# Adding x and the last bias in place early, and adding the passed-through mixture terms in PSUM, in a fused decoder-layer and mixture kernel

## The edit

- `plus_bias(g)` adds b3 to `x_all` in place, once the first layer norm has read it, where a buffer `xb3` was written from it; `layer_output(g)` adds `x_all`. Most of the calls of `plus_bias` stand earlier in GpSimd's list.
- ScalarE's `passes(g)` computes only the relu term `pass_r`; the two activations to `pass_x` go. GpSimd's `add_passes(g)` is one addition, pass_r + xnew, where it was two.
- `finish(g)` has two more VectorE instructions: for each of the two tiles, acc += c46 * z4 in the PSUM bank, before the addition of `rest`.
- The lists of all engines and of the banks are put in another order. GpSimd begins with `clear_values(0)`, `zero_keys(1)` and `self_mask()` ahead of `scales("pre", 0)`, TensorE does `scores("S", 0)` ahead of `x_ctx_to_fm(1)`, the query bank of group 0 is no longer behind `kk` 0, and near the end `add_passes(3)` stands behind `scales("4", 6)` and the roots and shifts of group 7.

```diff
             def plus_bias(g):
-                pool.wait_ge(x_first, 16) if g == 0 else pool.wait_ge(tokens_loaded[g], 32)
+                pool.wait_ge(z_ready["pre"], g + 1)
...
-                again(pool, "xb3", g, xnew_ready)
-                nc.gpsimd.tensor_tensor(xb3(g), x_all[:, g], pairs(row("b3")), ALU.add).then_inc(xb3_ready, 1)
+                nc.gpsimd.tensor_tensor(x_all[:, g], x_all[:, g], pairs(row("b3")), ALU.add).then_inc(xb3_ready, 1)
...
             def layer_output(g):
...
-                nc.gpsimd.tensor_tensor(xnew(g), xnew(g), xb3(g), ALU.add).then_inc(xnew_ready, 1)
+                nc.gpsimd.tensor_tensor(xnew(g), xnew(g), x_all[:, g], ALU.add).then_inc(xnew_ready, 1)
...
             def add_passes(g):
...
-                nc.gpsimd.tensor_tensor(rest(g), pass_x(g), pass_r(g), ALU.add).then_inc(rest_step, 1)
-                pool.wait_ge(rest_step, g + 1)
-                nc.gpsimd.tensor_tensor(rest(g), rest(g), xnew(g), ALU.add).then_inc(rest_ready, 1)
+                pool.wait_ge(xnew_ready, g + 1)
+                nc.gpsimd.tensor_tensor(rest(g), pass_r(g), xnew(g), ALU.add).then_inc(rest_ready, 1)
...
-            scales("pre", 0)
-            self_mask()
             clear_values(0)
             zero_keys(1)
+            self_mask()
+            scales("pre", 0)
+            clear_values(1)
             scales("pre", 1)
             scales("pre", 2)
-            clear_values(1)
-            zero_keys(2)
...
             add_taps(4)
+            scales("4", 6)
+            roots("3", 7)
+            shifts("3", 7)
+            plus_bias(7)
             add_passes(3)
-            roots("3", 7)
-            plus_bias(7)
-            shifts("3", 7)
-            scales("4", 6)
             layer_output(7)
...
             def finish(g):
                 psum = spare("acc", g)
                 dve.wait_ge(acc_done, g + 1)
+                dve.wait_ge(cw_ready, g + 1)
+                for p in range(PAIRS):
+                    part = psum[:, p * P:(p + 1) * P]
+                    last = nc.vector.scalar_tensor_tensor(out=part, in0=z["4"](g)[:, p], scalar=c46(g)[:, p:p + 1], in1=part,
+                                                          op0=ALU.mult, op1=ALU.add)
+                last.then_inc(pass_step, 1)
+                dve.wait_ge(pass_step, g + 1)
                 dve.wait_ge(rest_ready, g + 1)
...
             def passes(g):
                 act.wait_ge(cw_ready, g + 1)
-                again(act, "pass", g, rest_step)
+                again(act, "pass", g, rest_ready)
                 for p in range(PAIRS):
-                    nc.scalar.activation(pass_x(g)[:, p], z["4"](g)[:, p], ACT.Copy, scale=c46(g)[:, p:p + 1])
                     last = nc.scalar.activation(pass_r(g)[:, p], z["4"](g)[:, p], ACT.Relu, scale=cw(g)[:, p, EXP + 3:EXP + 4])
                 last.then_inc(pass_ready, 1)
...
             project_v(0)
+            scores("S", 0)
             x_ctx_to_fm(1)
-            scores("S", 0)
...
```

More of the change, by code:

```diff
@@ L206, in program @@
         tapped_ready, conv_step, conv_ready = sem("tapped"), sem("conv_step"), sem("conv_r")
-        pass_ready, rest_step, rest_ready, out_ready = (sem(n) for n in ("pass_r", "rest_step", "rest_r", "out_r"))
+        pass_ready, pass_step, rest_ready, out_ready = (sem(n) for n in ("pass_r", "pass_step", "rest_r", "out_r"))
         def again(engine, of, g, *ends):
@@ L350, in _ @@
             spread_keys(5)
+            load_mix()
             spread_keys(6)
@@ L491, in residual_biases @@
                 pool.wait_ge(pool_res, 1)
-            scales("pre", 0)
-            self_mask()
             clear_values(0)
             zero_keys(1)
+            self_mask()
+            scales("pre", 0)
+            clear_values(1)
             scales("pre", 1)
             scales("pre", 2)
-            clear_values(1)
-            zero_keys(2)
             residual_biases()
[L502 to L505, removed]
             scales("pre", 3)
             scales("pre", 4)
+            residual_self(0)
+            zero_keys(2)
+            residual_self(1)
+            clear_values(2)
+            plus_bias(0)
             scales("pre", 5)
-            scales("pre", 6)
-            scales("pre", 7)
+            zero_keys(3)
+            residual_self(2)
             roots("S", 0)
             shifts("S", 0)
-            residual_self(2)
+            scales("pre", 6)
+            plus_bias(1)
             clear_values(3)
+            scales("pre", 7)
+            residual_self(3)
             roots("S", 1)
+            plus_bias(2)
+            residual("C", "S", row("g1"), res1_b[:], 0)
             shifts("S", 1)
-            plus_bias(0)
-            residual_self(3)
-            residual("C", "S", row("g1"), res1_b[:], 0)
             residual_self(4)
             roots("S", 2)
-            plus_bias(1)
             roots("C", 0)
+            shifts("S", 2)
             shifts("C", 0)
-            shifts("S", 2)
+            clear_taps()
             roots("S", 3)
@@ L529, in _ @@
             residual_self(5)
+            roots("C", 1)
+            roots("S", 4)
+            shifts("C", 1)
             residual("C", "S", row("g1"), res1_b[:], 2)
-            roots("C", 1)
-            shifts("C", 1)
-            residual_self(6)
[L534 to L539, removed]
+            residual("3", "C", row("g2"), res2_b[:], 0)
+            residual("3", "C", row("g2"), res2_b[:], 1)
+            roots("C", 2)
+            shifts("S", 4)
+            roots("3", 0)
+            residual_self(6)
             shifts("3", 0)
-            residual("3", "C", row("g2"), res2_b[:], 1)
             shifts("C", 2)
@@ L544, in _ @@
             roots("S", 5)
+            scales("4", 0)
             shifts("S", 5)
-            scales("4", 0)
+            residual_self(7)
+            plus_bias(3)
             roots("3", 1)
-            residual_self(7)
             residual("C", "S", row("g1"), res1_b[:], 3)
             residual("C", "S", row("g1"), res1_b[:], 4)
+            residual("3", "C", row("g2"), res2_b[:], 2)
             shifts("3", 1)
+            plus_bias(4)
+            plus_bias(5)
             roots("C", 3)
+            shifts("C", 3)
             roots("S", 6)
-            residual("3", "C", row("g2"), res2_b[:], 2)
+            layer_output(1)
+            add_taps(0)
             shifts("S", 6)
[L556 to L559, removed]
+            residual("C", "S", row("g1"), res1_b[:], 5)
+            roots("3", 2)
+            plus_bias(6)
             scales("4", 1)
-            residual("3", "C", row("g2"), res2_b[:], 3)
-            roots("3", 2)
-            add_passes(0)
+            weigh_hidden(0)
             shifts("3", 2)
-            residual("C", "S", row("g1"), res1_b[:], 5)
+            residual("C", "S", row("g1"), res1_b[:], 6)
             layer_output(2)
-            plus_bias(3)
-            plus_bias(4)
-            residual("C", "S", row("g1"), res1_b[:], 6)
             roots("C", 4)
             roots("S", 7)
-            weigh_hidden(0)
-            shifts("C", 4)
+            scales("4", 2)
             shifts("S", 7)
-            scales("4", 2)
-            add_passes(1)
             add_taps(1)
             weigh_hidden(1)
-            residual("3", "C", row("g2"), res2_b[:], 4)
+            add_passes(0)
+            residual("3", "C", row("g2"), res2_b[:], 3)
             roots("3", 3)
@@ L582, in _ @@
             shifts("3", 3)
+            shifts("C", 4)
+            add_passes(1)
             shifts("C", 5)
+            residual("3", "C", row("g2"), res2_b[:], 4)
             layer_output(3)
+            add_passes(2)
             residual("3", "C", row("g2"), res2_b[:], 5)
+            residual("C", "S", row("g1"), res1_b[:], 7)
             scales("4", 3)
-            residual("C", "S", row("g1"), res1_b[:], 7)
-            add_taps(2)
-            add_passes(2)
             roots("C", 6)
             shifts("C", 6)
-            plus_bias(5)
+            add_taps(2)
+            roots("3", 4)
             residual("3", "C", row("g2"), res2_b[:], 6)
-            roots("3", 4)
             shifts("3", 4)
@@ L599, in _ @@
             layer_output(5)
+            weigh_hidden(2)
+            roots("C", 7)
             scales("4", 4)
-            roots("C", 7)
-            weigh_hidden(2)
             shifts("C", 7)
-            plus_bias(6)
+            add_taps(3)
             scales("4", 5)
-            add_taps(3)
             roots("3", 6)
@@ L621, in _ @@
             weigh_hidden(5)
+            add_passes(4)
+            add_passes(5)
             add_taps(5)
-            add_passes(4)
             weigh_hidden(6)
             add_taps(6)
-            add_passes(5)
             add_passes(6)
@@ L792, in _ @@
             heads_out("S", 0)
+            queries("S", 3)
+            cross_mask()
+            post_moments("S", 0)
             moments("pre", x_all[:, 7], 7)
-            queries("S", 3)
```

(239 more changed lines are left out.)

106 lines of the change are left out of this document (45 added, 61 removed), and 34 rows, old and new, of the table SPARE.

## What the kernel has to compute

```python
# attention: 16 heads of 8 features, masked softmax, biases on q, k, v and the output
h   = layernorm(x)
z1  = ln(h  + attention(h,  h,   causal_mask),  g1, b1)
z2  = ln(z1 + attention(z1, ctx, padding_mask), g2, b2)
z3  = ln(z2 + relu(z2 @ w1 + ff_b1) @ w2 + ff_b2, g3, b3)
xn  = x + z3                                # "xnew"
h4  = layernorm(xn)                         # "z4"
s   = sigmoid(h4 @ Wr);  top 2 of 8 of s + router_bias;  cw = their s, divided by their sum
routed = sum over 4 experts e of cw[e] * ((silu(h4 @ Wg[e]) * (h4 @ Wu[e])) @ Wd[e])
routed += cw[4] * h4 + cw[6] * h4           # c46 * h4
routed += cw[7] * relu(h4)
shared  = causal depthwise convolution of h4 over 4 tokens + conv_b
out = xn + routed + shared
```

## Where the time went without the edit

| | before |
|---|---|
| median of 3 runs | 241.46 us (241.44 to 241.56) |
| the profiled execution's own time | 242.72 us |
| its span | 240.9 us |
| busy: TensorE / ScalarE / VectorE / GpSimd | 208.3 / 182.3 / 169.3 / 147.1 us |
| GpSimd busy, 0 to 40 us / 200 to 213 us | 27.5 of 40 us / 12.0 of 13 us |
| granted TensorE clock, 200 to 213 / 213 to 228 / 228 to 241 us | 1.00 / 0.67 / 0.99 |
| chain that ended last | TensorE 50%, ScalarE 14%, GpSimd 13%, VectorE 8% |

### Its profile

The page is one execution under the profiler, slowest core; times in us unless marked ns, Lnnn a source line. Parts: engine busy times, 40 slices in busy tenths (PEclk is TensorE's granted clock), DMA queues, the critical chain, the costliest instruction groups (busy, mean ns, idle before and its releaser), DMA issues.

```text
span 240.9 us, 7630 instructions
## 1 busy us (share of the span) xinstructions
PE 208.3 (86%) x2882; PEld 170.4 (71%) x2882; DVE 169.3 (70%) x487; ACT 182.3 (76%) x363; POOL 147.1 (61%) x293
## 2 busy tenths in 40 slices
PE   0596999888988899999999999997999989958983
PEld 0365777575866778778797877886889777836872
DVE  1318987493974858569698898989877486766451
ACT  4566879648778777784989998799889878867670
POOL 7778724006302053052748597899798899999485
PEclk9999999979999799999999999999999999996599
DMA  6655410110001001000001000000000000000002
GB/s 162 184 181 164 142 50 0 46 46 0 3 3 46 0 3 46 3 5 0 3 3 35 11 4 3 1 3 4 3 0 24 1 23 24 1 0 24 3 22 65
DMA packets 13596, 8.08 MB, mean 34 GB/s; under 512 B 3192, under 2 KB 13304, under 8 KB 13560
## 3 DMA queue, kind: packets, MB, share of 16 engines
q1 hardware_dynamic: 12504, 7.07, 9.9%
q10 hardware_dynamic: 1056, 0.53, 0.8%
HBM read 4.45 MB, written 1.05 MB: 23 GB/s over the span
## 4 chain that ended last, share of the span: by engine, by line
PE 50%; ACT 14%; POOL 13%; issue 10%; DVE 8%; DMA 1%; SPq 1%; POOLq 1%; ACTq 0%; DVEq 0%
PE bankS L1411 7%; PE bankO L1431 6%; PE bankM L1531 5%; PE bankM L1554 4%; PE bankM L1484 4%; PE bankS L1401 4%; PE bankM L1521 3%; DVE rowmax L639 3%; PE bankM L1443 3%; ACT prob L992 3%; PE bankM L1471 3%; PE bankM L1503 2%; ACT probT L999 2%; PE bankM L1578 2%; DVE prob L643 2%
## 5 line engine op out<-in xcount | busy, mean ns | idle before, releaser
L639 DVE TENSOR_REDUCE rowmax<-bankS 128x16 f32<-128x1024 f32 x32 | 38.9, 1216 | 16.9 <-PE bankS L1401 16.9
L992 ACT ACTIVATE prob<-prob 128x1024 f32<-128x1024 f32 x32 | 33.5, 1055 | 8.8 <-DVE prob L643 8.7
L643 DVE TENSOR_TENSOR prob<-bankS,rowmax 128x1024 f32<-128x1024 f32 x32 | 39.2, 1225 | 1.1
L999 ACT ACTIVATE probT<-bankS 128x1024 f32<-128x1024 f32 x32 | 31.7, 1020 | 6.2 <-PE bankS L1411 5.9
L1411 PE MATMUL bankS<-const,prob 128*128 128x128 f32 x256 | 33.4, 278 | 1.5 <-ACT prob L992 1.4
L1431 PEld LDWEIGHTS bankO<-vbd,probT 128*64 128x64 f32 x1024 | 31.6, 138 | 3.7 <-issue 3.6
L1431 PE MATMUL bankO<-vbd,probT 128*64 128x18 f32 x1024 | 33.4, 212 | 0.1
L1411 PEld LDWEIGHTS bankS<-const,prob 128*128 128x128 f32 x256 | 28.9, 144 | 5.0 <-ACT prob L992 4.0
L436 POOL TENSOR_TENSOR root_S<-mv_S,const 128x2 f32<-128x2 f32 x8 | 5.6, 705 | 27.6 <-DVE mv_S L660 27.3
L1554 PE MATMUL bankM<-wgu_sb,z4T 128*128 128x256 f32 x64 | 19.8, 440 | 1.2 <-ACT z4T L1089 0.5
L1521 PE MATMUL bankM<-x2T,w_sb 128*128 128x256 f32 x64 | 16.7, 391 | 0.4 <-ACT x2T L1074 0.4
(11 more groups left out here) (153 smaller groups left out, 516.8 us busy)
## 6 DMA issues: line engine op xcount, KB each, us to landing
ka<-kT SPq DMA_DIRECT2D x30, 64.0 KB, 1.9
x_all<-x SPq DMA_DIRECT2D x8, 128.0 KB, 3.1
ctx_sb<-ctx SPq DMA_DIRECT2D x8, 128.0 KB, 3.6
out<-y_out SPq DMA_DIRECT2D x8, 128.0 KB, 1.8
rows<-rows_d SPq DMA_DIRECT2D x1, 640.0 KB, 3.9
w_sb<-w SPq DMA_DIRECT2D x2, 256.0 KB, 3.1
const<-const_d ACTq DMA_DIRECT2D x1, 136.0 KB, 2.8
ka<-kT ACTq DMA_DIRECT2D x2, 64.0 KB, 2.2
```

The lines of the kernel that those rows point to most:

```text
L639: nc.vector.tensor_reduce(out=rowmax[:, b, :], in_=sc, op=ALU.max, axis=AX_X).then_inc(max_done, 1)
L643: nc.vector.tensor_tensor(prob[:, b, :].rearrange("p (h k) -> p h k", k=SEQ), sc, rowmax[:, b, :].rearrange("p (h k) -> p h k", k=1).broad ...
L992: nc.scalar.activation(prob[:, n % 2, :], prob[:, n % 2, :], ACT.Exp).then_inc(exp_done, 1)
L999: nc.scalar.activation(probT[:, n % 2, :], PAIR[n % 2][:].rearrange("p a c -> p (a c)"), ACT.Copy).then_inc(copied, 1)
```

## A guess before measuring

TensorE is busiest, but a chain through all four engines (layer norm, transpose, matmul, VectorE's bank read-out) sets the end. Sum: -2 - 2 + 1.5 + 1.5 = -1 us, so 240.4 us, within 236.5 to 244.0 us.

## Measured

The kernel now needs 0.61% less time.

The changed kernel took 242.09 us (median of 20 runs, 238.46 to 245.30); the kernel before, run beside it on the same chips, took 242.32 us (241.44 to 243.41). The ratio is 0.9939, 95% interval 0.9911 to 0.9966: 0.6% faster, about 1.5 us. The ratio goes by the ten shorter of the changed kernel's 20 executions (238.46 to 241.39 us, mean granted clock 0.985 to 0.997), while the profiled one (243.70 us, 0.978) is among the ten longer ones, and over all 20 the medians are only 0.2 us apart. The profiled execution of before took 242.72 us, at 0.965.

A forecast was written before the change was run, and what follows sets the result against it.

The forecast's parts named there:

- an earlier layer norm: In the last 35 us, the layer norm for which TensorE waited 2.34 us comes about 2 us earlier: -2 us.
- the clock: In TensorE's slow stretch after that wait, a shorter wait may return up to 4 us; half counted: -2 us.
- a longer `finish`: Each finish holds its bank about 0.6 us longer; TensorE waits for some, and the last ends the program: +1.5 us.
- a late start: At the start, two clears and the mask precede the scales; first transposes about 4 us later: +1.5 us at the end.
- the early scores and the free query bank: At the start, these give back about 2 us of the roughly 4 us by which TensorE's first transposes come later.
- GpSimd's removed addition and ScalarE's removed activations: Per group, 0.73 us and two of 0.39 us; mostly off the path, but one group's lie on it near the end.

## Looking back

### Why the prediction came out right, and which of its terms did not

The forecast was 240.4 us from 241.46, one microsecond faster, as the sum -2 (an earlier layer norm) - 2 (the clock) + 1.5 (a longer `finish`) + 1.5 (a late start). The measured ratio of 0.9939 is about 1.5 us. The direction and the size agree, but in part by luck: the gain net of the finish (2.5 us; measured with the start repaired, 2.0% or 4.9 us) and the cost of the late start (1.5 us; measured 3.4 us) were both put about 2 us too small, and these errors cancel.

**Main cause.** Two reorderings pull against each other. The new order near the end, with the mixture's layer norm of group 6 moved ahead, wins about 4.3 us between the outputs of groups 2 and 3 (17.05 us before, 12.80 us after); put back to the old order, that stretch took 16.07 us again. The late start takes most of the gain back. With GpSimd's first scales back ahead of the memsets and nothing else altered, the changed kernel took 237.91 us, ratio 0.980: the rest of the change is worth 2.0%, and the start costs 1.4 points of that.

**The late start was mis-sized.** The prediction had TensorE's first transposes about 4 us later, gave 2 us back by the early scores and the free query bank, and counted 1.5 us at the end. The transposes did move, as ScalarE's layer norm went from 6.36 to 10.92 us. Almost nothing came back: the first row maximum was 4.2 us late in the changed kernel, 4.3 us late when the old kernel got the late start alone, and only 0.65 us early when the changed kernel got the early one. At the end it cost 3.4 us in the changed kernel by the ratios (4.7 us between the traces) and about 5 us in the old one (ratio 1.0219). The Trainium skill, in "PSUM — Partial Sum Buffer", section "Engine vs sequencer instructions", says that GpSimd's queue is strictly first in, first out. The trace agrees: the inputs of the scales were ready at 4.58 us, and they began at 9.27 us, after the clears. With the clears behind the scales the row maximum came 4.8 us earlier, so nothing needed them as soon.

**The removed instructions were no gain by themselves.** The prediction gave GpSimd's removed addition and ScalarE's removed activations a part of the first -2. With the new sums alone, in the old lists, the outputs of groups 0 to 2 came when they did before (group 2 at 202.57 against 202.61 us), TensorE's wait for the mixture norm was 2.14 us in place of 2.34, and the kernel was 1.6% slower. The addition had stood in time in which GpSimd would have waited 1.13 us for VectorE anyway: it was on the chain as the profile drew it, and not on the one that would take its place.

**The moved step was needed for the gain, but did not bring it by itself.** Its scales ended at 215.09 us before and at 210.34 us in the changed kernel with the start repaired, 4.75 us earlier and not 2; TensorE's transposes then began 3.2 us earlier (213.07 against 216.24 us). With the old order put back at this place of the changed kernel, TensorE waited 4.07 us and the ratio went from 0.994 to 1.012 (1.0011 to 1.0228). Moved alone in the old kernel, the step changed nothing (1.001): the transposes then waited until 216.27 us for a bank that VectorE had not read out. That trace points to VectorE's list or the order of the banks as what has to change with it; which of the two is enough was not tried.

**The longer finish had the right length; its price is not shown.** The two multiply-adds take 0.61 us (estimate 0.6). From the output of group 4 to that of group 7 it is 8.51 us before and 10.04 us after, 1.5 us more, as forecast. But with the old finish in the new lists the same stretch took 11.36 us, so it does not measure the finish. In the old lists, with the new sums, TensorE waited 1.17 us in place of 0.52 us for the bank of group 6's output. There the hidden values of group 7 wait for group 6's finish, in the new order of banks for group 5's.

**What the clock gave back stays open.** The prediction hoped for 2 us of the 4 that the half clock cost. In the traces TensorE ran at 0.50 from about 218 to 228 us before. In the changed kernel it fell later, after a stretch with 0.67 us of work in 2 us, and stood at 0.50 from 224.6 to about 231 us; the mean granted clock from 213 to 242 us is 0.88, and was 0.82. Some 3.5 us less at the half clock are worth up to 1.7 us, an estimate from the four matmuls that took 2.08 us there and 1.03 us at the full clock: near the 2 us counted. But this trace has a mean granted clock of 0.978 over its span, and there is no trace of the executions behind the ratio, with 0.985 to 0.997. The Trainium skill, in "TensorE: Matmul & The Clock Gate", section "What's actually happening", gives the engine two levels, 1.2 and 2.4 GHz. The trace agrees: stretches stand at 0.50 or 1.00, and those between contain a change.

**The new lists belong to the new sums.** With the old passes (three instructions more per group on ScalarE and GpSimd, two fewer on VectorE) in the new lists the kernel was 2.4% slower than before, and 3% slower than the changed one. In its trace the last output waits for GpSimd's second addition, until 241.21 us; where the rest is lost stays open. Neither half of the change was faster by itself, though the half with the new lists also carries the late start; the new lists with the old sums and the early start were not tried.

### What to carry to other kernels

In a kernel of hand-ordered queues, price the order apart from the arithmetic: here the new arithmetic alone cost 1.6%, the new order (with its late start) alone 2.4%, and one misplaced group of memsets at the start cost more than the whole change gained. Look at the first instruction that the first transposes need, and at what stands ahead of it in its queue: here a start 4.2 us late still cost 3.4 us or more at the end of 240 us. An instruction on the chain of waits is worth what the next releaser leaves of it, so look for when the inputs of its successor are ready before you count its duration.

### What the runs showed of the hardware

The length of TensorE's slow stretch did not follow the length of the wait ahead of it. After 2.34 us of idle time (the kernel before) it ran at 1.00 until about 218 us and then at 0.50 for about 10 us; after 4.07 us (the changed kernel with the old order near the end put back) it first ran at 1.00, then at about half for some 3 us, and was back at 1.00 at 224.6 us.
